# A graph network's last learned layer: units per quad, once-a-chunk steps moved, a narrow transpose replaced by a copy

## What was changed

- The number of units that VectorE adds varies by quad: `ADDED` is a table of 14 numbers (7, 7, 3, 3, 4, 2, 3, 2, 2, 2, 3, 3, 7, 7; their sum is 55, before 14 times 4 = 56). TensorE keeps 16 less that many.
- L1970 goes. The 64 rows that L1969 leaves in `p_z` hold the same values, and ScalarE copies them to `ht[0:64]` and the first 32 of them once more to `ht[64:96]`, two activations in place of one.
- The once-a-chunk items move to other steps on ScalarE and VectorE. The six `message` steps stand at pairs 14, 15, 18, 19, 20 and 22 (before 12 to 17).

```diff
-            ADDED = 4
-            KEPT = 16 - ADDED
+            STEPS = (14, 15, 18, 19, 20, 22)
+            ADDED = (7, 7, 3, 3, 4, 2, 3, 2, 2, 2, 3, 3, 7, 7)
...
-                p_zt, p_ht = p_z[:, 0:4 * P], p_z[0:96, 4 * P:8 * P].bitcast(BF16)
+                p_zt, p_ht = p_z[:, 0:4 * P], p_z[0:64, 4 * P:8 * P].bitcast(BF16)
...
-                                nc.tensor.transpose(p_ht[0:64, t * P:(t + 1) * P], hs[b][:, 4 * q + t, :], ident_b[:])
-                                last = nc.tensor.transpose(p_ht[64:96, t * P:(t + 1) * P], hs[b][:, 4 * q + t, 0:32], ident_b[:])
+                                last = nc.tensor.transpose(p_ht[:, t * P:(t + 1) * P], hs[b][:, 4 * q + t, :], ident_b[:])
...
-                            for k in range(part * KEPT // 4, (part + 1) * KEPT // 4):
+                            kept = 16 - ADDED[q]
+                            for k in range(part * kept // 4, (part + 1) * kept // 4):
...
-                            A.activation(ht[q % 2], p_ht, ACT.Copy).then_inc(zt_ready, 1)
+                            A.activation(ht[q % 2][0:64], p_ht, ACT.Copy)
+                            A.activation(ht[q % 2][64:96], p_ht[0:32], ACT.Copy).then_inc(zt_ready, 1)
...
```

On ScalarE (`j`): `dst_half` 6, 7 to 8, 9; `unit_part` 10, 15, 20 to 12, 16, 20; `high` 13 to 14; `low` 21 to 18; `msg_mask_half` 8, 9 to 10, 11; `msg_half` 18, 19 to 23, 24. On VectorE (`pr`):

```diff
-            V.tensor_tensor(of[:, :, 0:ADDED, :], of[:, :, 0:ADDED, :], of[:, :, KEPT:16, :], ALU.add).then_inc(units_added, 1)
+            some = ADDED[q]
+            V.tensor_tensor(of[:, :, 0:some, :], of[:, :, 0:some, :], of[:, :, 16 - some:16, :], ALU.add).then_inc(units_added, 1)
...
-                                    if pr in (4, 5):
-                                        fill_scan(nxt, pr - 4)
-                                    if pr == 7:
-                                        p_terms(nxt, other, 0, times)
-                                    if pr == 9:
-                                        p_terms(nxt, other, 1, times)
-                                    if pr in (10, 11):
-                                        p_sum(nxt, pr - 10)
+                                    if pr in (4, 6):
+                                        fill_scan(nxt, (pr - 4) // 2)
+                                    if pr in (8, 10):
+                                        p_terms(nxt, other, (pr - 8) // 2, times)
+                                    if pr in (11, 12):
+                                        p_sum(nxt, pr - 11)
                                     if pr == 13:
                                         unit_rest(nxt, other, 0)
-                                    if pr == 18:
+                                    if pr == 16:
+                                        leave(nxt, other)
+                                    if pr == 17:
                                         unit_rest(nxt, other, 1)
-                                    if pr == 19:
-                                        leave(nxt, other)
-                                if not first and 12 <= pr < 18:
-                                    message(c - 1, other, here - other, pr - 12, second)
+                                if not first and pr in STEPS:
+                                    message(c - 1, other, here - other, STEPS.index(pr), second)
```

More of the change, by code:

```diff
@@ L1994, in sums @@
                                     pe.wait_ge(red_out, c * Q + q)
-                            for k in range(part * KEPT // 4, (part + 1) * KEPT // 4):
+                            kept = 16 - ADDED[q]
+                            for k in range(part * kept // 4, (part + 1) * kept // 4):
                                 last = nc.tensor.matmul(p_sum6, ident[:], prod[prod_buffer(b, q)][:, :, k, :],
-                                                        start=(k == 0), stop=(k == KEPT - 1))
+                                                        start=(k == 0), stop=(k == kept - 1))
                             if part == 3:
@@ L2161, in one_chunk @@
                                             take(nxt, other, times, first)
-                                        if j in (6, 7):
-                                            dst_half(nxt, other, j - 6)
-                                        if j == 10:
+                                        if j in (8, 9):
+                                            dst_half(nxt, other, j - 8)
+                                        if j == 12:
                                             unit_part(nxt, other, times, 0)
-                                        if j == 13:
+                                        if j == 14:
                                             high(nxt, other)
-                                        if j == 15:
+                                        if j == 16:
                                             unit_part(nxt, other, times, 1)
+                                        if j == 18:
+                                            low(nxt, other)
                                         if j == 20:
                                             unit_part(nxt, other, times, 2)
-                                        if j == 21:
-                                            low(nxt, other)
                                     if before:
@@ L2176, in one_chunk @@
                                             tanhs(c - 1, other)
[L2177 to L2180, removed]
+                                        if j in (10, 11):
+                                            msg_mask_half(c - 1, j - 10)
+                                        if j in (23, 24):
+                                            msg_half(c - 1, j - 23, second)
                         for half in range(2):
```

## The computation

```python
x = _layernorm(x + _L0_gnn_ref(x, edge_index, edge_weight1, edge_attr_3, edge_attr_5, L0_gnn_W))
x = _layernorm(x + _L1_gnn_ref(src, dst, x, ...))
x = _layernorm(x + _L2_gnn_ref(x, src, dst, edge_attr_3, edge_attr_10, edge_weight, L2_gnn_W1, L2_gnn_W2))
x = _layernorm(x + _L3_gnn_ref(x, edge_index))
```

```python
h = 2.0 ** 0.5 * relu(emb @ W1 / 10.0 ** 0.5)                    # 16 hidden units
w = (h @ W2 / 16.0 ** 0.5).reshape(E, 7, 16, 8)                  # seven weight matrices per edge
s_out = PW_S * (einsum(xs, wa_s) + INV_SQRT3 * einsum(xv, y1, wb_s))
g_out = PW_S * (einsum(xs, wa_g) + INV_SQRT3 * einsum(xv, y1, wb_g))
v_out = PW_V * (INV_SQRT3 * einsum(xs, y1, wc) + INV_SQRT3 * einsum(xv, wd) + einsum(xv, y2, W3J121, we))
edge_ftr = concatenate([1.593 * tanh(s_out), (1.593 * tanh(g_out)[:, :, None] * v_out)], axis=1) * norm[:, None]
return segment_sum(edge_ftr, edge_dst)
```

## Baseline

| | |
|---|---|
| median of 3 runs | 13048.11 us |
| profiled execution | 13047.31 us |
| its span (first to last instruction) | 13045.3 us |
| mean granted TensorE clock | 0.714 of full speed |
| last learned layer | about 9409 to 12311 us |
| records of L1996 | 9408 |
| records of L1970 | 1568 |

### Profiler output for the unedited kernel

The page is one execution under the profiler, slowest core; times in us unless marked ns, Lnnn a source line. Parts: engine busy times, 40 slices in busy tenths (PEclk is TensorE's granted clock), DMA queues, the critical chain, the costliest instruction groups (busy, mean ns, idle before and its releaser), DMA issues. The chain is left out here.

```text
span 13045.3 us, 195324 instructions
## 1 busy us (share of the span) xinstructions
PE 5831.6 (45%) x83238; PEld 5160.6 (40%) x83238; DVE 5177.0 (40%) x5503; ACT 1973.6 (15%) x2675; POOL 7561.5 (58%) x7346
## 2 busy tenths in 40 slices
PE   1000000310000199989994000000079999999779
PEld 0000000200000199989993000000057777777578
DVE  4455544930000211111101333232268888888611
ACT  1111111000000000000000112121034444444200
POOL 5777777677777621111213777777777666665140
PEclk6555555555555599989995555555589999999889
DMA  4555554000000299979993111111111111111179
GB/s 167 178 167 167 181 182 139 7 0 0 0 0 0 72 358 354 364 270 363 356 362 80 37 43 42 37 42 33 30 25 41 36 34 34 41 34 33 37 287 341
DMA packets 506705, 1622.48 MB, mean 124 GB/s; under 512 B 223736, under 2 KB 306032, under 8 KB 414768
## 3 DMA queue, kind: packets, MB, share of 16 engines
q1 hardware_dynamic: 252928, 1371.92, 28.2%
q0 software_dynamic: 234368, 154.18, 6.7%
q10 hardware_dynamic: 18608, 84.35, 1.7%
HBM read 1262.49 MB, written 352.41 MB: 124 GB/s over the span
## 5 line engine op out<-in xcount | busy, mean ns | idle before, releaser
L204 POOL DMA_INDIRECT z_l<-table,idx_l x1568 | 1812.2, 1156 | 791.1 <-issue 493.4
L204 POOL DMA_INDIRECT g_l<-table_l,idx_l x1568 | 1649.1, 1052 | 511.3 <-issue 501.2
L889 POOL DMA_INDIRECT adj<-worth,sq x1568 | 1546.1, 986 | 545.7 <-issue 509.6
L204 POOL DMA_INDIRECT g_gat<-table,idx_gat x1568 | 1479.5, 944 | 514.0 <-issue 499.8
L1996 PE MATMUL p_t<-prod,ident 128*128 128x192 f32 x9408 | 1740.4, 335 | 1.7 <-ACT sq L2058 1.7
L1996 PEld LDWEIGHTS p_t<-prod,ident 128*128 128x128 f32 x9408 | 1530.5, 192 | 55.6 <-issue 1.5
L1090 PE MATMUL p_h<-wd,emb_s 80*128 80x128 f32 x392 | 104.2, 444 | 2009.1 <-ACT hid L1146 1844.3
L1660 PE MATMUL pr<-diag,ones 128*128 128x256 f32 x2 | 1.2, 714 | 2110.5 <-DVE diag L1678 2110.5
L1090 PEld LDWEIGHTS p_h<-wd,emb_s 80*128 80x128 f32 x392 | 87.8, 327 | 2025.4 <-ACT hid L1146 1852.6
L2267 DVE TENSOR_TENSOR prod<-p_t,h_l 128x768 f32<-128x768 f32 x784 | 745.5, 951 | 328.3 <-PE p_t L1986 211.3
L414 PE MATMUL pc_l<-spread,cross_lo 128*128 128x448 f32 x28 | 25.3, 1023 | 1842.9 <-DVE spread L418 1678.6
(11 more groups left out here) (471 smaller groups left out, 12076.4 us busy)
## 6 DMA issues: line engine op xcount, KB each, us to landing
cells_cheb<-adj SPq DMA_DIRECT2D x560, 1344.0 KB
adj<-zeros SPq DMA_DIRECT2D x28, 7056.0 KB, 25.9
cells_l<-adj SPq DMA_DIRECT2D x140, 1344.0 KB
cells_cheb<-adj SPq DMA_DIRECT2D x56, 672.0 KB
gat_rows<-prod_gat ACTq DMA_DIRECT2D x28, 952.0 KB, 3.7
g_l<-table_l,idx_l POOLq DMA_INDIRECT x1568
start_rows<-zeros SPq DMA_DIRECT2D x28, 896.0 KB, 4.3
scanned_rows<-msg_l ACTq DMA_DIRECT2D x28, 896.0 KB, 9.7
```

Source lines behind the costliest of these rows:

```text
L204: return pool.indirect_dma_start(out=dest, out_offset=None, in_=table_ap, in_offset=bass.IndirectOffsetOnAxis(ap=index, axis=0))
L889: pool.indirect_dma_start(out=adj, out_offset=bass.IndirectOffsetOnAxis(ap=cell[:, t:t + 1], axis=0), in_=worth_u[:, t:t + 1], in_offset=N ...
```

## Forecast, written ahead of the run

TensorE was taken as the bound, VectorE next at 86.2 us per chunk. Chunk gains of 253, 18, 6 and 12 make 289; less 10 for small waits, 13047 - 279 = 12768, forecast 12770 us, range 12725 to 12880.

## Measured

Change in run time: -2.2%.

Four runs of the changed kernel took 12744.48, 12762.49, 12765.59 and 12767.01 us, median 12764.04, beside 13045.53 for the kernel before (4 runs). The ratio is 0.978 with a 95% interval of 0.9763 to 0.9797: 281 us less. Forecast were 12770 us and a range of 12725 to 12880.

A forecast was written before the change was run, and what follows sets the result against it.

The forecast's parts named there:

- What bounded before: Last learned layer: TensorE bounds at 6.60 us per quad, 198.00 us per two chunks, with VectorE 13% behind.
- Narrow transposes: TensorE's transposes: L1970's shape change costs 0.07 to 0.08 us per step; without it a quad takes 0.71, not 1.55, gain 0.84.
- rival 1: TensorE's transposes: the price sits in the matmul, not the shape change; gain 0.32, step 6.28, 12880 us; chance 12%.
- Units: VectorE's additions and products at 1.0 ns per element: 85.9 us busy per chunk, 86.2 with gaps, so VectorE becomes the bound.
- What stays on top: Delays beyond VectorE's 86.2 us per chunk: 0.3 and 4.2 us per two chunks, making 176.9 against 198.0.
- The two-back buffer: Last quad of a `b` = 1 chunk, waiting for sums two quads back: 4.28 us shrinks to 0.3.
- TensorE's jump back: TensorE's loop turn, once per two chunks: products 1.8 us late, then `fill_scan` held 2.36; 4.2 together, bounds 0 and 8.
- A sign that missed: TensorE's waits for VectorE (L1985 on L2270, L1996 on L2276) grow many times over 7.1 us per two chunks.
- GpSimd: Row gathers: 56 per chunk take about 85 us beside a chunk of 88, so covered, barely.
- rival 2: GpSimd's gathers bound at 90 to 92 us per chunk; time 12820 to 12850 us; chance 9%.
- Edits taken at nothing: Second ScalarE copy (0.58 us, 0.5 in pitch), moved items and later starts load all stay covered; uncovered copy costs 7 per chunk.
- Rival 3: TensorE's clock: pauses in each quad bring half clock; at a third of the time 13370 us, slower than before; chance 3%.

The follow-up runs named there:

- e1: Kernel before, with L1970 transposing all 64 hidden columns (into partitions 64 to 127) instead of 32; 12929.35 us, ratio 0.9903.
- e10: Changed kernel with four units added on VectorE in every quad (56 in all), moved steps kept; 12807.68 us, ratio 0.9822 to the kernel before.
- e5: Changed kernel with 48 gathers per chunk instead of 56, the other 8 columns gathered once ahead of the loop; 12734.36 us, ratio 0.9759 to before.
- e12: Changed kernel with 41 units on VectorE, two 64-column transposes of the hidden units and a single ScalarE copy; 12728.98 us, ratio 0.9760 to before.
- e7: Changed kernel with 41 units per chunk on VectorE instead of 55, 14 more matmuls on TensorE; 12754.09 us, ratio 0.9774 to before.

## Afterwards

### Why the prediction was right, and where it was not

- **What bounded before.** Right. TensorE's step of 6.60 is gone and two chunks fell by 20.8 us (198.0 to 177.2; forecast 176.9). Over chunks 2 to 25 the mean is 20.5 and the gain 246 us, where the forecast had 253 for as many chunks.
- **Narrow transposes.** The mechanism was right, the size was low: gain 0.99 per quad, not 0.84 (1.55 to 0.56). I counted every step as the 0.08 from L1968 to L1969. In the rows of after an L1968 of the next tile starts together with L1969 (both 10443.39), which no row of before could show, since L1970 always stood between them. That it writes the other half of the array is an inference from e1, where L1969 and L1970 start together and write different halves. The lower bound of 0.32 and rival 1 fell with e1. The 0.15 us more gained little, for VectorE bounds once TensorE's step is about 0.5 us shorter (6.60 against 86.2 / 14 = 6.16).
- **Units.** The per-element rate held. The groups of L2278 in two chunks:

```profile
L2278 DVE TENSOR_TENSOR prod<-prod 128x1344 f32<-128x1344 f32 x8 | 12.5, 1558 | 0.3
L2278 DVE TENSOR_TENSOR prod<-prod 128x576 f32<-128x576 f32 x10 | 7.6, 758 | 0.3
L2278 DVE TENSOR_TENSOR prod<-prod 128x384 f32<-128x384 f32 x8 | 4.5, 558 | 0.3
```

  1558, 758 and 558 ns are 0.07 to 0.10 us above the 1.46, 0.69 and 0.49 counted from start to start, as 958 is 0.08 above 0.88 before. The even chunk is 85.9, forecast 86.2.
- **What stays on top.** 4.5 us were forecast per two chunks, 5.4 measured, but of other parts. The two-back buffer: 0.35, forecast 0.3. TensorE's jump back: 4.2 forecast, 0.61 seen at `fill_scan` and nothing at the products. VectorE's own jump, 1.67: not in the forecast at all. It was there before as 2.61 us, and I had counted that as a wait for TensorE, part of the 24.4, without asking what else each wait covered. The gathers, 2.35: next point. The sum was close because these errors cancelled, and that part is luck.
- **A sign that missed.** TensorE's waits for VectorE were to grow many times over 7.1 us; they are 15.6, about twice. The other signs came: transposes 0.56, VectorE's waits 5.3 (under 8), clock 0.98.
- **GpSimd.** This step failed. "The same loss of 13.5 of 83.5 spread over a chunk of 88 makes it about 85. It is covered, barely": it is 88.7 and not covered. The term mis-sized is the loss beside VectorE: about 15 us over the undisturbed 70, and 18.7 measured. I took it to go with the total length of the additions, which stays. e10 has that total with additions of 0.96 us, 1154 ns per gather and 82.3 us; the change has four additions of 1.56 per chunk, 1265 ns and 88.7. I had named "if GpSimd no longer waits for indices" as what would make the prediction wrong; it came true, and rival 2 is half true: the gathers set the pace beside VectorE and not far above it, so they cost 33 us (e5) and not 50 to 80. By the rule of the Trainium skill ("SBUF — State Buffer", SBUF: two separate sides), a VectorE operation with two SBUF inputs and a GpSimd operation that reads SBUF exclude each other, and the one who comes second waits for the whole of the other's instruction. That agrees with a gather of 2.25 us that starts at 10577.45, 0.13 after an addition of 1.56 us, where an undisturbed one takes 0.94; I had used the rule for the total and not for the length of one.

```profile
10577.45 2.25 POOL L204 DMA_INDIRECT z_l<-table,idx_l  x1 [0.30 <-issue]
10580.01 0.94 POOL L204 DMA_INDIRECT z_l<-table,idx_l  x1 [0.31 <-issue]
```

  The length of the addition is not all of it. `message` has the same operation of 1.55 us in both kernels (L2312). First after, then e10:

```profile
10559.38 1.55 DVE L2312 TENSOR_TENSOR zf<-zf,agg 128x1344 f32<-128x1344 f32 x1
10559.51 2.24 POOL L204 DMA_INDIRECT z_l<-table,idx_l  x1 [0.30 <-issue]
```

```profile
10585.36 1.55 DVE L2312 TENSOR_TENSOR zf<-zf,agg 128x1344 f32<-128x1344 f32 x1
10585.08 1.18 POOL L204 DMA_INDIRECT z_l<-table,idx_l  x1 [0.30 <-issue]
```

  A gather that starts 0.12 or 0.13 us behind such an operation ends 0.82 us behind its end, whatever its length (0.96, 1.08, 1.40 or 1.55 us: gathers of 1.65, 1.78, 2.10 and 2.24); one that starts 0.27 or 0.28 us ahead of it takes 1.18. This repeats from chunk to chunk at L2248, L2288, L2305 and L2312, which all meet a gather in the first way after and in the second in e10. So the table of units changed both how long the additions are and where the gathers fall beside the other operations. What each is worth of the 111 ns was not tried by itself.

- **Edits taken at nothing.** The second copy (584 ns, pitch 0.6) was covered in the even chunks, which are full of VectorE. In the odd ones it stands in the late chain behind the gather; yet e12, without it, has no shorter stage than e7 (2595.2 and 2592.2 us), so it costs nothing that these two traces can tell. The starts arrived in time: `starts_half` shows no wait for the load.
- **The clock.** Rival 3 did not occur: 0.98 granted over the stage, as before. TensorE's waits for VectorE, 15.6 us per two chunks and none over 2.5, leave the even chunk at 1.00. The wait of 4.15 us in the odd chunk is followed by half clock, 0.83 in the table row of those 10 us:

```profile
10511.00:10521.00 10.00, 5.93 (x38) 4.96 (x37) 9.90 (x12) 6.45 (x10) 7.87 (x8) 0.83 0.10 14
```

### What to carry to other kernels

When a small matmul seems dear, look at the steps in start time around it and at the shapes on both sides; a wider one of the same shape as its neighbours can be free. Before a stall is counted as gain, list what else lies inside it (here VectorE's own loop jump and the slack of the gathers), since that comes to light when it goes. And a background engine's cost beside another depends on how long the other's single instructions are and where its own fall among them, not only on their sum: ask it anew whenever work is cut otherwise. Last, when two kernels differ by 10 to 30 us of 12700, read the changed stage in their traces before the medians.

### What the runs showed of the hardware

- Transposes writing 64 columns in the two halves of the array start 0.01 us apart; a step into or out of a 32-column one is 0.15 to 0.16 us (e1).
- A gather's mean on GpSimd was 1154 ns beside additions of 0.96 us (e10) and 1265 beside a mix with four of 1.56 us per chunk, with nearly the same sum; alone it takes 0.94 us.
- A gather that starts 0.12 or 0.13 us behind the start of a VectorE operation with both inputs in SBUF ends 0.82 us behind its end, for operations of 0.96 us (e10) and of 1.08, 1.40 and 1.55 us (after).
- A loop's jump back costs VectorE too: from 3.2 us on from the start of the last operation (1.56 us long after, 0.96 before) to the next pair. It was free as long as VectorE had slack (before), and shows as a pause of 1.67 us after.
